# Attention rounds of a two-layer cross-attention and expert kernel: the value products issued in two halves, one between each two scores

## What was changed

`weigh` is called once for each of its two token tiles: four heads' products with token tile 0, then with token tile 1, summed in the same PSUM tile. The waits stay before the first half, the signal after the second. The second shifted pair of each two moves up to the even `pr`, so that the order on TensorE is: score, shifted, score, shifted, score, half of weigh, score, half of weigh. On VectorE each transpose of a group is put behind the score that now stands ahead of the second half; the reading of the router's logits comes before the last score as it did, and the last transpose behind that score.

```diff
                 score(1, 0)
+                score(1, 1)
                 if lc is not None:
                     turn_group(0)
-                score(1, 1)
...
                 score(3, 0)
+                score(3, 1)
                 if lc is not None:
                     turn_group(1)
-                score(3, 1)
-                if lc is not None:
                     h = Steps(dve, v_ot, HEAD_STEPS * t.n + 2)
                     invert(h)
...
                 score(5, 0)
+                score(5, 1)
                 if lc is not None:
                     turn_group(2)
-                score(5, 1)
                 score(6, 0)
...
                 score(7, 0)
-                if lc is not None:
-                    turn_group(3)
                 if lr is not None and ls is not None:
                     read_logits()
                 score(7, 1)
+                if lc is not None:
+                    turn_group(3)
...
-            def weigh(t, lc, j):
-
-                pe.wait_ge(a_exp, 8 * t.n + 2 * j + 2)
-                wait(pe, v_ot, HEAD_STEPS * t.n + (-3, 1, 2, 6)[j])
-                for a in range(TT):
-                    for g in range(4):
-                        ins = mm(PO[32 * g:32 * g + 32, 0:T], VA[t.par][:, a, 4 * j + g, :],
-                                 PT[(2 * j + g // 2) % 4][:, g % 2, a, :], start=(a == 0), stop=(a == TT - 1))
-                ins.then_inc(p_pv, 1)
+            def weigh(t, j, a):
+
+                if a == 0:
+                    pe.wait_ge(a_exp, 8 * t.n + 2 * j + 2)
+                    wait(pe, v_ot, HEAD_STEPS * t.n + (-3, 1, 2, 6)[j])
+                for g in range(4):
+                    ins = mm(PO[32 * g:32 * g + 32, 0:T], VA[t.par][:, a, 4 * j + g, :],
+                             PT[(2 * j + g // 2) % 4][:, g % 2, a, :], start=(a == 0), stop=(a == TT - 1))
+                if a == TT - 1:
+                    ins.then_inc(p_pv, 1)
...
                     for pr in range(NH // 2):
                         if ls is not None:
                             scores(t.next(), pr, 0, before, projected)
-                        if pr + 2 < NH // 2:
-                            shifted(t, lc, pr + 2)
-                        if pr % 2:
-                            weigh(t, lc, pr // 2)
+                        if pr % 2 == 0:
+                            if pr + 2 < NH // 2:
+                                shifted(t, lc, pr + 2)
+                        else:
+                            weigh(t, pr // 2, 0)
                         if ls is not None:
                             scores(t.next(), pr, 1, before, projected)
+                        if pr % 2 == 0:
+                            if pr + 3 < NH // 2:
+                                shifted(t, lc, pr + 3)
+                        else:
+                            weigh(t, pr // 2, 1)
```

## The program it belongs to

```python
scores = jnp.einsum('bhqd,bhkd->bhqk', q, k) / jnp.sqrt(jnp.float32(hd))
scores = jnp.where(mask, scores, -jnp.inf)        # layer 0
...
scores = scores + decay[None, None, :, :]         # layer 1
...
attn = jax.nn.softmax(scores, axis=-1)
ctx = jnp.einsum('bhqk,bhkd->bhqd', attn, v)
out = ctx @ Wo + bo

x = x + L0_xattn(layernorm(x), ctx_1024)          # layer 0
x = x + L0_ffn(layernorm(x))                      # experts choose tokens
x = x + L1_xattn(layernorm(x), ctx_1024)          # layer 1
h = x + self_attention(layer_norm(x))             # layer 2, inside L1_ffn
x = x + (h + moe(layer_norm(h)))                  # tokens choose experts
```

## Baseline

| | |
|---|---|
| profiled execution, its time / its span | 1260.48 us / 1258.2 us |
| TensorE matmuls busy | 1091.7 us (87%) |
| VectorE / ScalarE / GpSimd busy | 595.6 / 415.3 / 404.0 us |
| mean granted TensorE clock | 0.936 of full speed |
| scores (L1500), layer 0 to 2: busy, idle before them | 144.1 us, 47.2 us |
| shifted (L1521): busy, idle before | 142.0 us, 20.6 us |
| weigh (L1536), 1536 matmuls: busy, idle before | 107.4 us, 0.7 us |
| maxima in layers 0 and 1 (L1175), one head | 418 ns busy of one |
| maximum in layer 2 (L1170), two heads | 672 ns busy of one |

### One profiled run, no edit

One profiled execution on the slowest core, in us unless ns is written; L12 is line 12 of the kernel. 1 busy time (PEld: TensorE's weight loads), 2 busy tenths in 40 slices (PEclk: granted clock), 3 DMA queues, 4 the chain that ended last, 5 costly groups with the idle time before them and its releaser, 6 DMA issues.

```text
span 1258.2 us, 18559 instructions
## 1 busy us (share of the span) xinstructions
PE 1091.7 (87%) x6616; PEld 734.5 (58%) x6616; DVE 595.6 (47%) x2176; ACT 415.3 (33%) x576; POOL 404.0 (32%) x352
## 2 busy tenths in 40 slices
PE   3699998837999999979999999889887289999995
PEld 3356565424666688846666666556553146666665
DVE  4677876563000000266777766878775701111111
ACT  2254444312222211324443445544543032222220
POOL 4353433005143444322211223323320141344433
PEclk9699999867999999979999999999988589999998
DMA  6734554422144333462343322345362032434421
GB/s 178 194 90 132 139 138 115 147 63 72 58 153 149 125 126 101 121 160 86 110 113 108 78 77 77 102 123 132 93 177 86 30 96 68 142 126 120 135 80 39
DMA packets 94640, 140.29 MB, mean 111 GB/s; under 512 B 17560, under 2 KB 74719, under 8 KB 94548
## 3 DMA queue, kind: packets, MB, share of 16 engines
q1 hardware_dynamic: 85332, 114.52, 31.8%
q0 software_dynamic: 9216, 24.58, 6.3%
HBM read 103.41 MB, written 35.66 MB: 111 GB/s over the span
## 4 chain that ended last, share of the span: by engine, by line
PE 70%; DVE 13%; issue 6%; ACT 4%; DMA 4%; POOL 1%; SPq 1%; POOLq 0%; DVEq 0%; ACTq 0%
PE PTT L1684 18%; PE PS L1699 8%; PE PO L1536 8%; PE PS L1477 6%; PE PTT L1521 5%; DVE JUNK L1175 4%; PE PS L1500 4%; PE PM L1699 4%; PE PO L1699 4%; PE PS L1485 3%; PE PM L1561 3%; ACT XINT L870 2%; PE PTT L1519 2%; PE PTT L1526 2%; DVE MX L1170 2%
## 5 line engine op out<-in xcount | busy, mean ns | idle before, releaser
L1684 PE MATMUL PTT<-YALL,WREG 128*128 128x512 f32 (+1 forms) x576 | 227.9, 555 | 3.7 <-issue 2.9
L870 ACT ACTIVATE XINT<-PTT 128x1024 f32<-128x1024 f32 x192 | 191.4, 1025 | 109.4 <-PE PTT L1521 74.7
L1500 PE MATMUL PS<-STK 96*128 96x256 bf16 x768 | 144.1, 290 | 47.2 <-DVE MX L1175 28.0
L1684 PEld LDWEIGHTS PTT<-YALL,WREG 128*128 128x128 f32 x576 | 111.1, 194 | 112.0 <-issue 108.2
L649 POOL TENSOR_TENSOR RSTD<-VE,POWH 128x2 f32<-128x2 f32 x48 | 34.4, 716 | 392.2 <-DVE VE L1010 391.9
L1521 PE MATMUL PTT<-STK 99*128 99x256 bf16 (+1 forms) x768 | 142.0, 284 | 20.6 <-ACT XINT L870 15.5
L1500 PEld LDWEIGHTS PS<-STK 96*128 96x128 bf16 x768 | 58.6, 101 | 128.7 <-DVE MX L1175 62.4
L1699 PE MATMUL PS<-WREG,STK 128*128 128x256 f32 x512 | 113.0, 379 | 0.0
L1521 PEld LDWEIGHTS PTT<-STK 99*128 99x128 bf16 (+1 forms) x768 | 74.6, 101 | 59.4 <-ACT XINT L870 26.0
L1175 DVE CUSTOM_DVE_ANT_0 JUNK<-PS,XINT 128x256 bf16<-128x256 f32 x256 | 94.2, 418 | 31.2 <-PE PS L1500 29.5
L1699 PEld LDWEIGHTS PS<-WREG,STK 128*128 128x128 f32 x512 | 97.4, 190 | 18.2 <-issue 5.7
(11 more groups left out here) (195 smaller groups left out, 1613.2 us busy)
## 6 DMA issues: line engine op xcount, KB each, us to landing
WREG<-in_w SPq DMA_DIRECT2D x32, 1024.0 KB, 6.2
query_key_parts<-QKP SPq DMA_DIRECT2D x24, 768.0 KB, 3.7
STK<-query_key_parts SPq DMA_DIRECT2D x96, 192.0 KB, 3.5
STK<-query_key_parts SPq DMA_DIRECT2D x96, 128.0 KB, 3.5
STK<-query_key_parts SPq DMA_DIRECT2D x96, 64.0 KB, 3.8
YALL<-in_ctxT SPq DMA_DIRECT2D x16, 256.0 KB, 3.1
WQKV<-in_wqkv SPq DMA_DIRECT2D x3, 768.0 KB, 5.1
Xall<-in_x SPq DMA_DIRECT2D x8, 256.0 KB, 6.7
```

Of the source, the lines that this page charges most:

```text
L870: nc.scalar.activation(PT[pr % 4].rearrange("p h a t -> p (h a t)"), PTT[pr % 2][:, :, :].rearrange("p h k -> p (h k)"), ACT.Exp).then_inc ...
L1500: ins = mm(bk[:, h * T:(h + 1) * T], QS[q.par][0:KSTK, 2 * hp + h, a * P:(a + 1) * P], KS[q.par][0:KSTK, 2 * hp + h, :], start=True, stop= ...
L1684: ins = mm(PTT[k % 4 // 2][:, k % 2, 0:cols.stop - cols.start], W1[par][:, c, f * P:(f + 1) * P], ZT[par][:, c, cols], start=(c == 0), sto ...
```

## Measured

Run time went up by 1.2%.

The changed kernel takes 1272.05 us (median of 4 runs, 1270.0 to 1272.61) against 1257.31 us for the kernel before: ratio 1.0119, 95% interval 1.0099 to 1.0138. Run once more in a later comparison, it took 1265.6 us (median of 6 runs) against 1258.03 us, ratio 1.0056, interval 1.0039 to 1.0073. Both are slower, by 14.7 and by 7.6 us; the intervals do not overlap, so the size is known only between these two.

A forecast was written before the change was run, and what follows sets the result against it. TensorE, 87% busy, was taken to bound the attention rounds. About 12 us gained from waits, against about 12 for entries after hiding and 4 at round starts, gave 4 us slower, 1261 us; 1246 to 1273 held 8 in 10.

The forecast's parts named there:

- Direction: Whole kernel: 4 us slower, 1261 us; chances 0.45 slower by over 0.3%, 0.25 within 0.3%, 0.30 faster by over 0.3%.
- The cost of a second entry: Each weigh entered twice, column groups filling and draining again: 0.11 to 0.2 us, 96 times, 10 to 19 us.
- How much of it hides behind VectorE in layer 2: Part of the second-entry cost hides in layer 2; about 12 us for entries remain of 10 to 19.
- The waits given back: Mid-round score waits removed: 0.75 us a layer-1 round, perhaps 0.7 in layer 2, nearly none in layer 0; about 12 us.
- The waits at the end of a round stay: Score waits at a round's end remain, since no shifted pair is left there; no gain counted.
- The start of a round: shifted(3) waits for ScalarE's exponential with one score filling, not two: up to 0.22 us in some 20 rounds, 4 us lost.
- The rival that a second entry costs only 0.05 us: Weights load behind the score, layer 2 returns all waits: 17 us gained against 5 and 3, 1248 us; no separate chance.

## Review

### Why the prediction was right in direction and low in size

The main cause of the measured outcome is that each of the four weighs in a round is entered and left twice instead of once. A kernel that was the one before in everything, but for a single matmul of the next score set between the two halves of each weigh, took 1280.48 us against 1259.6 us: 20.9 us between the medians, 19.4 us by the ratio 1.0154, for 88 interruptions, so 0.22 to 0.24 us each, and about 0.25 us each in full-clock rounds of layers 0 and 1. Of that, shorter waits for VectorE give back a large part: with a half behind each of the two scores and the shifted pairs in their old places the kernel took 1266.11 us, 6.5 to 7 us more than before, so 12 to 14 us came back (by the spacing of the scores and VectorE's changed list together, which were not told apart). Moving the shifted pairs alone, with the weighs whole, left the time where it was, 1259.97 us against 1259.6 us. The changed kernel itself was 14.7 us slower in one comparison and 7.6 us in another.

- **Direction: right.** The forecast was 4 us slower, 1261 us, with the entries outweighing the waits. The measured 1272.05 us lies inside the range of 1246 to 1273 us, 1 us from its upper end, and the loss of 14.7 us is more than three times the forecast one; the repeated run, 7.6 us slower, is nearer.
- **The cost of a second entry: mis-sized.** This is the step that failed. The forecast counted 0.11 to 0.2 us, 96 times, 10 to 19 us, and about 12 us in its sum; about 20 us were measured. It is 0.25 us at full clock: 0.1 us for the item ahead of each half, which takes 0.31 us and not 0.22, and 0.15 us because two halves take 1.15 us where the whole took 1.00. It occurs 88 times, as the last round of layer 0 and the last of layer 2 have no scores to put between.
- **How much of it hides behind VectorE in layer 2: a little too much counted.** The interruption alone made a layer-2 round at full clock 0.84 us longer, of about 1.0 us in layers 0 and 1; so 0.2 us a round hid, some 1.5 us over the layer, where the step from 10 to 19 us (14.5 in the middle) down to 12 counted 2.5.
- **The waits given back: the sum right, its places not.** 12 us were forecast; between the kernel that only interrupts the weighs and the one that also spaces the scores, 19.4 - 7.0 = 12.4 us were measured by the ratios and 14.4 us by the medians. Layer 1 gave 0.79 us a round (0.75 forecast). Layer 0, forecast at nearly none, gave 0.5 us, and layer 2, forecast at 0.7 us, gave 0.36 us. That the sum came out is luck, as two errors cancel.
- **"The waits at the end of a round stay": wrong in part.** In a layer-0 round, half a weigh now parts the fifth last score from the fourth last. That is 0.57 us in which VectorE reads, and the waits there fell from 1.4 to 1.1 us.
- **The start of a round: the mechanism right, a small sum.** The shifted product of pair 3 waits for ScalarE with one score ahead of it instead of two; its printed wait in layer 0 grew from 0.37 to 0.59 us. Put back, together with pair 7 near the end, it gave 0.22 us in a round of layer 0 and as much in layer 2, and lost 0.07 us in layer 1: about 2 us in all, where 4 us were forecast; the whole time did not resolve it (1267.94 against 1265.6 us). With whole weighs the forecast also missed a gain: moving the pairs alone took 0.55 us from a layer-1 round. In the kernel with halves it took only 0.06 us there (27.17 against 27.23 us); the halves already part those scores.
- **The rival that a second entry costs only 0.05 us, because its weights are loaded behind the score: refuted.** The interruptions cost 0.22 us or more each. In the trace the weight load ahead of nearly each half begins 0.21 us after the last one ended, at the same time as the half's first matmul, with no wait for a semaphore at the second half. Full-width weights have no such gap: four full-width float32 transposes between bfloat16 items take 0.44 us and cost nothing extra.

The Trainium skill, TensorEngine Tiling, section "Key Properties", says that changing the tiling mode, and not just the tile, drains TensorE. The trace agrees: the extra time stands at the borders between matmuls of 128 columns and those of 32 columns, 0.1 us going in and 0.15 us in the two halves together.

Two things stay open. Why the change measured 14.7 us once and 7.6 us once was settled only in part: rounds at full clock in the middle of a layer are equal to 0.01 us in its two profiles, and the shorter executions had the higher mean clock (0.935 to 0.943 against 0.933 to 0.936), which by the estimate of 0.8 us for 0.001 is about half of the difference; a layer-2 round took 28.85 us at 0.88 of the clock and 26.07 us at full clock. And the exit was not measured apart from the work. If a half's own work is half of the whole's, 1.00 us for the whole and 0.57 us for a half leave 0.14 us for each exit (an estimate), beside 0.1 us for each entry.

### What to carry to other kernels

Count a split item not by its work, which stays, but by its borders: read from the timeline what the item costs from start to start, what the item ahead of it costs there and elsewhere, and multiply the difference by the number of new borders. Here it paid to keep the column-tiled matmuls (those of 32 columns) in one unbroken run: splitting one of 1.00 us cost a quarter of it, 1.03 us in a layer-0 round, twice the 0.5 us that spacing the scores gave back there. And a wait that disappears from the page is no gain by itself: here 12.8 us of idle time before scores went, and TensorE was 13.9 us more busy with the same matmuls, beside longer waits for ScalarE. Before a growing wait is read as a cause, compare the counts of records: 22 missing ones were printed as idle time of what stood behind them.

### What the runs showed of the hardware that was not expected

- Entering and leaving four-way column-tiled matmuls costs about 0.25 us in all at full clock (0.57 us for a half against 0.50, and 0.31 us for the score ahead against 0.22), and in the rows shown it appears as longer start-to-start distances of both neighbours, not as a wait of TensorE.
- Right behind a half, the next eight full-width float32 products (the value projections at the end of a layer-0 round) took 1.84 us from start to start, and 1.73 us behind a score: 132.75 to 134.59 with the change, 156.45 to 158.18 before.
- Full-width matmuls of float32 and bfloat16 follow each other at no such cost (0.22 us, then 0.44 us for four transposes).
- The rounds in the middle of a layer repeat to 0.01 us at full clock, while the medians of the same kernel in two comparisons lay 6.5 us apart (1272.05 and 1265.6 us). Round lengths told apart orders that the whole time did not.
